# Ids loaded ahead of waiting transfers, and a last layer with stationary weights, in an embedding tower

**Trace summary.** One profiled execution on the slowest core, in us unless ns is written; L12 is line 12 of the kernel. 1 busy time (PEld: TensorE's weight loads), 2 busy tenths in 40 slices (PEclk: granted clock), 3 DMA queues, 4 the chain that ended last, 5 costly groups with the idle time before them and its releaser, 6 DMA issues.

```text
span 419.6 us, 14835 instructions
## 1 busy us (share of the span) xinstructions
PE 349.1 (83%) x6194; PEld 324.9 (77%) x6194; DVE 258.4 (62%) x751; ACT 171.5 (41%) x244; POOL 271.1 (65%) x286
## 2 busy tenths in 40 slices
PE   0567723078977899999999999899999999999997
PEld 0556613077976899889997999799978998899986
DVE  2799564036862387729791879378845885497121
ACT  1266143034531165407450646244524653265422
POOL 6777750377777777777777777777777777770000
PEclk9996876569989699999999999999999999999999
DMA  6659451222342232323242314233312332230000
GB/s 148 174 150 237 85 161 25 76 57 54 61 81 53 61 83 56 83 50 87 54 83 54 87 50 85 54 57 80 86 50 58 83 78 61 53 81 12 1 2 1
DMA packets 26995, 30.92 MB, mean 74 GB/s; under 512 B 10417, under 2 KB 20913, under 8 KB 26978
## 3 DMA queue, kind: packets, MB, share of 16 engines
q0 software_dynamic: 8896, 18.24, 16.7%
q10 hardware_dynamic: 12576, 5.22, 8.0%
q1 hardware_dynamic: 5506, 7.23, 6.6%
HBM read 30.61 MB, written 0.05 MB: 73 GB/s over the span
## 4 chain that ended last, share of the span: by engine, by line
PE 69%; POOL 15%; issue 9%; DMA 4%; ACT 2%; SPq 0%; POOLq 0%; DVE 0%
PE xb L499 32%; POOL rows L239 15%; PE gb L519 12%; PE mb L538 7%; PE mb L546 6%; PE tb L507 6%; DMA idx<-ids 2%; DMA rows<-tbl,idx 2%; PE mb L554 2%; ACT emb L341 1%; PE mb L530 1%; PE xb L606 1%; PE mb L630 0%; PE tb L606 0%; PE gb L606 0%
## 5 line engine op out<-in xcount | busy, mean ns | idle before, releaser
L239 POOL DMA_INDIRECT rows<-tbl,idx x278 | 270.3, 972 | 106.2 <-issue 103.1
L281 DVE TENSOR_SCALAR onehot<-idb,rown 125x256 fp32r<-125x256 uint16 x674 | 208.0, 383 | 56.8 <-PE xb L499 45.4
L499 PE MATMUL xb<-onehot,tab 125*128 125x256 f32 x1348 | 191.3, 298 | 19.4 <-DVE onehot L281 19.4
L499 PEld LDWEIGHTS xb<-onehot,tab 125*128 125x128 f32 x1348 | 176.3, 201 | 21.0 <-issue 20.0
L349 ACT ACTIVATE emb<-tb 128x384 f32<-128x384 f32 (+1 forms) x80 | 89.1, 1114 | 40.9 <-PE tb L507 40.4
L341 ACT ACTIVATE emb<-xb 128x256 f32<-128x256 f32 x77 | 53.2, 691 | 65.4 <-PE xb L499 65.4
L507 PE MATMUL tb<-ident,rows 128*128 128x128 f32 x278 | 47.2, 290 | 31.7 <-DMA rows<-tbl,idx 31.5
L519 PE MATMUL gb<-emb 128*32 128x27 f32 x4096 | 55.5, 198 | 15.9 <-ACT emb L341 5.2
L519 PEld LDWEIGHTS gb<-emb 128*32 128x32 f32 x4096 | 46.5, 111 | 27.8 <-issue 25.5
L290 DVE STREAM_TRANSPOSE zrow<-gb 128x864 f32<-128x864 f32 x16 | 17.3, 1082 | 77.3 <-PE gb L519 73.0
L507 PEld LDWEIGHTS tb<-ident,rows 128*128 128x128 f32 x278 | 34.8, 150 | 34.7 <-issue 21.8
(11 more groups left out here) (42 smaller groups left out, 73.4 us busy)
## 6 DMA issues: line engine op xcount, KB each, us to landing
idb<-ids_u ACTq DMA_DIRECT2D x14, 320.0 KB
rows<-tbl,idx POOLq DMA_INDIRECT x278, 2.6
raw<-tbl SPq DMA_DIRECT2D x6, 448.0 KB
raw<-tbl SPq DMA_DIRECT2D x4, 560.0 KB
w1s<-w SPq DMA_DIRECT2D x1, 512.0 KB, 5.8
w2s<-w SPq DMA_DIRECT2D x1, 512.0 KB, 7.8
raw<-tbl SPq DMA_DIRECT2D x6, 52.0 KB
raw<-tbl SPq DMA_DIRECT2D x4, 65.0 KB
```

Source lines behind the costliest of these rows:

```text
L239: pool.indirect_dma_start(out=rows[s][:, FG * g + j, :], out_offset=None, in_=tables[f][:, :], in_offset=bass.IndirectOffsetOnAxis(ap=idx[ ...
L281: ins = dve.tensor_scalar(onehot[slot][:, i, :], idb[0:KR, f, :], rown[:, tcol[KT[f]] + t:tcol[KT[f]] + t + 1], None, ALU.is_equal)
L499: ins = pe.matmul(bank[:, 0:PAIR], tab[f][:, part, t, :], onehot[slot][:, i, :], start=(t == 0 and part == 0), stop=(t == KT[f] - 1 and pa ...
```

**Starting point.**

| what | value |
|---|---|
| median time of three runs | 420.14 us |
| the profiled execution: its own time, its span | 421.39 us, 419.6 us |
| TensorE matmul busy | 349.1 us (83%), 6194 instructions |
| VectorE, ScalarE, GpSimd busy | 258.4, 171.5, 271.1 us |
| mean granted TensorE clock | 0.939 of full speed |
| chain that ended last | TensorE 69%, GpSimd 15%, issue 9%, DMA 4% |
| last layer (L554) on that chain | 2% |
| W2 load, issue to landing | 7.8 us |
| W3 load, issue to landing | 8.3 us |
| TensorE busy, granted clock, 72 to 92 us | 5.75 of 20 us, 0.50 |
| TensorE busy, granted clock, 190 to 230 us | 38.77 of 40 us, 1.00 |

**Task.**

```
e = stack([tbl_f[ids[:, f]] for f in range(27)], axis=1)   # 2048 x 27 x 128, fp32
z = einsum('bnd,bmd->bnm', e, e)[:, i, j]                  # i < j: 351 products per sample
h = concat([z, dense_ctx], axis=1)                         # 2048 x 367
h = maximum(h @ W_top1 + b_top1, 0)                        # 512
h = maximum(h @ W_top2 + b_top2, 0)                        # 256
y = h @ W_top3                                             # 2048 x 1
```

**Change tried.** On SyncE, the ids of pair 1 are issued ahead of table 7 (first tile) and ahead of the wait for the second gram (second tile), in place of behind the loads of W2 and W3. In the last layer W3 becomes the stationary operand and the hidden samples the moving one. The 256 samples of a pair are cut into four quarters of 64, each written to a row of its own in one of four column groups of the array (PSUM partitions 0, 32, 64, 96). The result tile and the output take the new layout.

```diff
+YC = PAIR // 4
...
+            def load_next_ids(p, s):
+                for g in range(TG):
+                    sp.wait_ge(s_rows[s][g], gathered(p, g))
+                load_ids(p + 1, s)
...
             sp.dma_start(b2s[:, :], b2).then_inc(s_wts, 16)
+            load_next_ids(0, 0)
             load_table(NOH0)

             sp.wait_ge(s_g, 1)
             load_table(NOH0 + 1)
             load_table(NOH0 + 2)
+            load_next_ids(0, 1)
             sp.wait_ge(s_g, 2)
             sp.dma_start(w2s[:, :, :], w2.rearrange("(c p) n -> p c n", p=P)).then_inc(s_wts, 16)
             sp.dma_start(w3s[:, :], w3).then_inc(s_wts, 16)
-            def step(p):
-                for s in range(2):
-                    for g in range(TG):
-                        sp.wait_ge(s_rows[s][g], gathered(p, g))
-                    load_ids(p + 1, s)
-            step(0)
             with sp.Fori(1, NPAIR - 1) as p:
-                step(p)
+                for s in range(2):
+                    load_next_ids(p, s)
             sp.wait_ge(s_la, 6)
-            sp.dma_start(out, y[:, :]).then_inc(s_out, 16)
+            sp.dma_start(out, y[0:P:GP, :]).then_inc(s_out, 16)
...
-                    act.activation(y[:, bass.ds(p * 2, 2)], mb[1][:, 0:2], ACT.Copy).then_inc(s_y, 1)
+                    act.activation(y[:, bass.ds(p * YC, YC)], mb[1][:, 0:YC], ACT.Copy).then_inc(s_y, 1)
...
-            act.activation(y[:, 2 * q:2 * q + 2], xb[0][:, 0:2], ACT.Copy).then_inc(s_la, 1)
+            act.activation(y[:, YC * q:YC * q + YC], xb[0][:, 0:YC], ACT.Copy).then_inc(s_la, 1)
...
             def layer3(p):
                 pe.wait_ge(s_mf, p * 3 + 3)
-                for s in range(2):
-                    for k in range(H2 // P):
-                        ins = pe.matmul(mb[1][:, s:s + 1], h2[:, k, s * P:s * P + P], w3s[:, k:k + 1],
+                for k in range(H2 // P):
+                    for q in range(4):
+                        ins = pe.matmul(mb[1][GP * q:GP * q + 1, 0:YC], w3s[:, k:k + 1], h2[:, k, q * YC:q * YC + YC],
                                         start=(k == 0), stop=(k == H2 // P - 1))
...
             def tile_layer3(s):
                 for k in range(H2 // P):
-                    ins = pe.matmul(xb[0][:, s:s + 1], h2[:, k, s * P:s * P + P], w3s[:, k:k + 1],
-                                    start=(k == 0), stop=(k == H2 // P - 1))
+                    for q in (2 * s, 2 * s + 1):
+                        ins = pe.matmul(xb[0][GP * q:GP * q + 1, 0:YC], w3s[:, k:k + 1], h2[:, k, q * YC:q * YC + YC],
+                                        start=(k == 0), stop=(k == H2 // P - 1))
```

More of the change, by code:

```diff
@@ L128, in dlrm_tower @@
         upper = h12[0:KR, :, :].rearrange("p c b -> p (c b)")[:, 0:KMAX * D].rearrange("p (t d) -> p t d", d=D)
-        y = sb("y", [P, 2 * NPAIR], fp32)
+        y = sb("y", [P, YC * NPAIR], fp32)
         w1s = sb("w1s", [P, KC, H1], fp32)
@@ L214, in _ @@
             sp.dma_start(w3s[:, :], w3).then_inc(s_wts, 16)
-            def step(p):
+            with sp.Fori(1, NPAIR - 1) as p:
                 for s in range(2):
-                    for g in range(TG):
-                        sp.wait_ge(s_rows[s][g], gathered(p, g))
-                    load_ids(p + 1, s)
-            step(0)
-            with sp.Fori(1, NPAIR - 1) as p:
-                step(p)
+                    load_next_ids(p, s)
             sp.wait_ge(s_la, 6)
-            sp.dma_start(out, y[:, :]).then_inc(s_out, 16)
+            sp.dma_start(out, y[0:P:GP, :]).then_inc(s_out, 16)
             sp.wait_ge(s_out, 16)
@@ L662 @@
     ids_u = nc.dram_tensor("ids_u", (NOH, BATCH), mybir.dt.uint16, kind="Internal").ap()
-    out = nc.dram_tensor("out", (P, 2 * NPAIR), mybir.dt.float32, kind="ExternalOutput").ap()
+    out = nc.dram_tensor("out", (4, YC * NPAIR), mybir.dt.float32, kind="ExternalOutput").ap()
     dlrm_tower(nc, ap["ids"], ap["ids_t"], ids_u, ap["dense"], [ap[f"tbl_{f}"] for f in range(NF)],
@@ L666 @@
     result = run_bass_kernel_spmd(nc, [arrays], core_ids=[0])
-    return np.ascontiguousarray(result.results[0]["out"].T).reshape(BATCH, 1)
+    y = result.results[0]["out"].reshape(4, NPAIR, YC)
+    return np.ascontiguousarray(y.transpose(1, 0, 2)).reshape(BATCH, 1)
```

**Effect.** Change in run time: -3.4%.

The changed kernel takes 404.75 us (median of four runs, 403.92 to 407.26) against 419.93 us before in the same comparison: ratio 0.9657, 95% interval 0.9606 to 0.9709. Measured a second time it took 402.68 us against 420.01 us, ratio 0.9569 (0.9479 to 0.9659). The ratios leave disturbed runs out, so they are not exactly the quotients of the medians. The prediction was 404 us, 400 to 408.5.

A forecast was written before the change was run, and what follows sets the result against it. TensorE was taken as the limit from the second pair on, with step 1's start held by pair 1's late ids. 420.1 - 13 (early ids) - 3 (last layer) = 404 us, 8 times in 10 between 400 and 408.5 us.

The forecast's parts named there:

- GpSimd goes on at about 60 us: Start of step 1: with pair 1's ids early, GpSimd resumes at about 60 us, first four rows landed before 70 us.
- TensorE's start is then held by the weights: Start of step 1: TensorE waits for W3, so its start moves from 86.25 only to about 78.5 us, 7.7 us.
- The waits for rows in the lookups go: Step 1, second lookup to gram: nearly all of 6.7 us of gather waits and low clock after them should go.
- The new last layer saves 3 us: Last layer: 0.6 us in place of 1.05 us, 0.45 us saved, 3 us over seven, tail included.
- The way to the other side: Short last-layer instructions cost 190 ns each, gathers hold weights back, TensorE starts no earlier: 427.5 us; chance of slower 0.02.

**Why the prediction was right, and which of its terms were off.**

**The main cause.** The early issue of pair 1's ids made the kernel faster, nearly alone. With that part alone the kernel took 405.05 us, ratio 0.9639 to the kernel before (0.9558 to 0.972), about 15 us; the whole change gave 0.9657 (404.75 us) in one measurement and 0.9569 (402.68 us) in another. With the new last layer alone it took 416.92 us, ratio 0.9955 (0.991 to 1.0), about 2 us. Even the issue for the first tile of the pair is enough: with the second tile's ids left behind the weights the kernel took 402.0 us.

**GpSimd goes on at about 60 us: right.** The first gather of pair 1 was issued at 58.99 us in place of 79.82 us, and its 20.19 us of idle time became 0.30 us.

**TensorE's start is then held by the weights: right in kind, 1.3 us too early.** The prediction had it at about 78.5 us, later by about 1 us for the slower load; it came at 80.80 us, released by the load of W3. Before the change it was 86.25 us, so 5.45 us were won and not 6.7. The load took 8.73 us against 8.3 us, and 0.33 us more passed from its landing to TensorE's first instruction, which the prediction did not count. The rest, 1.65 us, is the later issue (71.74 against 70.09 us): SyncE issues the weights behind the gram, and that ended at 71.27 us in this run. When the same kernel ran again the gram ended at 69.66 us and TensorE restarted at 79.74 us. With W2 and W3 taken out of the wait TensorE restarted at 71.68 us and the kernel took 398.91 us, so it was this wait and no other.

**The waits for rows in the lookups go: right.** The prediction gave 6.7 us to the stretch from the second lookup to the gram. It fell from 35.07 to 28.43 us, 6.64 us, and is now as long as one pair later (28.4 us). The stretch ahead of it, from the restart to the second lookup, lost another 1.35 us (5.70 to 4.35), which the sum did not have; in the second run of the changed kernel it took 5.53 us, after an earlier restart. Together the ids brought 5.45 + 1.35 + 6.64 = 13.4 us up to the gram, and 13.3 us in the second run, against a forecast of 13 (7.7 + 6.7 - 1, 13.4 before it was rounded).

**The new last layer saves 3 us: too much by the changed kernel's own traces, which show about 1.7 us.** The prediction took 0.6 us for the new layer, 0.45 us less than the old. It takes even less, 0.40 us. But the step counted the layer's busy time and not the distance to the next work: 0.23 us of idle time stand behind it, and from its start to the next transposes it is 0.64 us against 0.92 us, 0.28 us saved. The gram ahead of it takes 4.0 to 4.1 us where 3.9 to 4.0 stood, which takes back a part. Over five steady steps the traces show 216.42 us before and 215.28 and 215.38 us after, 0.2 us per step. Seven times that, with 0.23 us in the tail, is about 1.7 us. The term is not settled, though: three traces of variants with the new layer took 214.27 to 214.86 us for the same five steps, which by the same sum would be up to 3.2 us, and the layer alone saved between nothing and 3.8 us by its measured ratio.

**What filled the gap.** Behind the gram of step 1 TensorE ran partly at the low clock, 1.2 of 2.4 GHz, and the prediction had no term for it. Before the change the last layer took 1.87 us, the next transposes 1.09, the lookup 3.49, against 1.05, 0.63 and 2.16 us later; the granted clock was 0.53 from 141 to 147 us and 1.00 in the 3 us behind it. In the changed kernel's first trace this stretch was at full clock, but the second layer before it took 4.79 us (granted clock 0.76 from 118.9 to 123.7 us); in its second trace that took 3.72 us. From the gram to the start of step 3 it was 61.3 us before and 59.4 and 57.1 us in the two traces of the changed kernel. The early ids with the old layer took 58.9 us, the new layer with the old ids 60.3, but the early ids with the new layer in one column group 60.5. So the slow pieces do not go with the layer, and no run shows that the early ids remove them: their size varies from trace to trace, and what sets it was not tried.

**The way to the other side** needed 190 ns for each of the 16 short instructions, 3.0 us; they took 0.40 us together. It also needed the weights held back to 86 us by the gathers; the load of W3 landed 0.4 us slower. (Its sum, 420.1 + 14 - 6.7, gives 427.4 us and not 427.5.)

So the time of 404 us rests on a rightly read mechanism for 13 of the 16 us. For the other 3 us the traces (419.6 against 403.2 us, 16.4 us apart) show about 1.7 us from the layer and about 1.3 us from the stretch of varying clock. That these add up to the forecast 3 us is luck.

The Trainium skill, "TensorE: Matmul & The Clock Gate", section "Part 3: Packing small matmuls — row/col tiling", says that matmuls whose outputs start at different multiples of 32 partitions use different column groups and run at the same time. The runs agree: 256 samples through one group took 1.02 us, through four groups 0.40 us. Four groups that shared the work perfectly would take a quarter of 1.02 us, 0.26 us; that is an estimate, and the measured 0.40 us decides.

**What stays open.** A gram of a steady step takes 4.0 to 4.1 us in the two traces of the changed kernel. In the traces with the new layer alone, with the first tile's ids alone moved early, and with W2 and W3 off the wait, some of the same grams take 3.5 to 3.8 us, though TensorE's instructions in these steps are the same but for one wait. No run here tells why, nor whether the new layer has a part in it. It leaves the share of the layer between about 1.7 and 3.2 us.

**What to carry to other kernels.**

On an engine that issues loads in program order, a load that is small but needed soon must not stand behind a wait that belongs to others: look for the engine that is idle with "issue" as the reason, and follow its input back to the queue it is issued from. When such a wait is removed, ask at once which wait ends next, and price the gain by the distance to that one. Price a short piece by the distance from its start to the next work, not by its busy time: here 0.65 us of busy time saved were 0.28 us on the path.

**What the runs showed of the hardware that was not expected.**

- Row gathers that run beside other loads land late. Beside the loads of one-hot ids and of W2 the rows of a gather issued at 70.58 us were used at 79.28 us, 8.7 us later; in the kernel before, a gather issued 3 us behind a load of one-hot ids landed after 5.0 us (issued at 113.69 us), and one with no such load beside it was used after 2.7 us (83.57 to 86.25 us).
- A one-column weight load takes 82 ns in the profile and a 128-column one 190 ns, yet four column loads with 256-column matmuls (0.95 us to the next work) are no faster than eight 128-column loads with one-column matmuls (0.92 us).
- The same gram of 256 instructions takes 3.5 to 4.1 us while GpSimd gathers, and 2.35 us in the last step, when the gathers are over, at a granted clock of 1.00 in both. The changed kernel, all engines, from 380 us:

```profile
385.42 2.35 PE L522 MATMUL gb<-emb 128*32 128x27 f32 x256
387.61 0.40 PE L558 MATMUL mb<-h,w3s 128*1 128x64 f32 x16
```

That is up to 1.7 us per gram, with two grams per step. All other transfers had ended by then too (DMA share 0.00 from 379 to 390 us, 0.26 from 190 to 230 us). What ties the gram to them was not tried.
